# Scaling by W after the adjacency product, hid made in another order, and a new rule for when scatters wait

### What is the reference?

```python
x = x + adj @ (layernorm(x) * W)                      # adj is 3327 x 3327, W has 256 entries
n = layernorm(x)
scores = n @ Wg + bg
top, idx = top_k(scores, 2)
y_e = relu(n @ W1[e] + b1[e]) @ W2[e] + b2[e]         # for the two experts of each row
x = x + sum over the two of softmax(top) * y_e
```

### What does the change do?

W no longer multiplies x ahead of the product: hid is layernorm(x) alone, and each finished row tile of the product is multiplied by W in the operation that scales it. VectorE normalises the even blocks and ScalarE the odd ones, ScalarE makes every high part and GpSimd every low part. The lists that interleave this work with the first row tile are now one for VectorE and one for ScalarE. The adjacency product of a block is three matmuls of 256 columns into one accumulator in place of one of 512 and one of 256. The first two weight units are requested ahead of the stores and waits of the third row tile, and the later ones earlier in the queue's order. Since W must live longer, the slot tables move to other memory. The landing of scatters is counted by parity of the tile; a scatter waits for its predecessor only where the expert changes, by a table made on VectorE in two more steps. The product down does all of its first half before its second.

```diff
-        HIDDEN_BY = [
-            [("stats", 4), ("root", 0), ("pair", 0), ("stats", 6), ("pair", 1), ("stats", 10),
-             ("root", 1), ("pair", 2)],
-            [("pair", 3), ("pair", 4), ("stats", 14)],
-            [("stats", 18), ("root", 2), ("pair", 5), ("pair", 6), ("stats", 20)],
-            [("pair", 7), ("stats", 24)],
-            [("pair", 8), ("stats", NT), ("root", 3), ("pair", 9), ("pair", 10)],
-            [("pair", 11), ("pair", 12), ("pair", 13)]]
+        NORM_BY = [
+            [("stats", 4), ("stats", 6), ("root", 0), ("pair", 0), ("pair", 1), ("stats", 10), ("root", 1),
+             ("pair", 2), ("pair", 3), ("pair", 4), ("stats", 14)],
+            [("stats", 18), ("root", 2), ("pair", 5), ("pair", 6), ("pair", 7), ("pair", 8), ("stats", 20)],
+            [("stats", NT), ("root", 3), ("pair", 9), ("pair", 10)],
+            [("pair", 11), ("pair", 12)],
+            [], []]
+        SPLIT_BY = [
+            [("root", 0), ("pair", 0), ("pair", 1), ("root", 1), ("pair", 2)],
+            [("pair", 3), ("pair", 4), ("root", 2)],
+            [("pair", 5), ("pair", 6), ("root", 3)],
+            [("pair", 7), ("pair", 8)],
+            [("pair", 9), ("pair", 10)],
+            [("pair", 11), ("pair", 12)]]
...
+                        begins = isinstance(i, int) and i == 2
+                        if begins:
+                            unit(r, 0)
+                            unit(r, 1)
                         if not (isinstance(i, int) and i < 2):
                             store_x1(i - 2, s)
+                        if weights and not begins:
+                            unit(r, 2 * s)
+                        if not (isinstance(i, int) and i < 2):
                             sp.wait_ge(x1_st[s], 16 * r)
                             sp.wait_ge(norm2, i - 1)
                         load_rows(sp, xin[:, s, :], x, i, xin_ld[s])
-                        if weights:
-                            for u in (2 * s, 2 * s + 1):
-                                sp.wait_ge(w_lo, 4 * r + u - 2 - 1)
-                                load_weights(r - 1, u)
+                        if weights and not begins:
+                            unit(r, 2 * s + 1)
+
+                def unit(r, u):
+                    sp.wait_ge(w_lo, 4 * r + u - 2 - 1)
+                    load_weights(r - 1, u)
...
                 # ScalarE, for a pair of row blocks
+                    t = 2 * j
+                    act.wait_ge(shift1, part_of(t + 1) + 1)
+                    nc.scalar.activation(x_all[:, t + 1, :], x_all[:, t + 1, :], ACT.Identity,
+                                         bias=shift_x[:, t + 1:t + 2], scale=rstd_x[:, t + 1:t + 2]) \
+                        .then_inc(odd_norm, 1)
+                    act.wait_ge(even_norm, j + 1)
+                    nc.scalar.activation(hid[:, t, 0, :], x_all[:, t, :], ACT.Copy).then_inc(hid_hi, 1)
+                    act.wait_ge(odd_norm, j + 1)
+                    nc.scalar.activation(hid[:, t + 1, 0, :], x_all[:, t + 1, :], ACT.Copy).then_inc(hid_hi, 1)
...
                 # GpSimd
+                for t in range(NT):
+                    pool.wait_ge(hid_hi, t + 1)
+                    nc.gpsimd.tensor_tensor(hid[:, t, 1, :], x_all[:, t, :], hid[:, t, 0, :], ALU.subtract) \
+                        .then_inc(hid_lo, 1)
...
+                step(nc.vector.tensor_tensor(differs[:, 1:TILES], e_f[:, 1:TILES], e_f[:, 0:TILES - 1],
+                                             ALU.not_equal))
+                dve.wait_ge(zcount_set, 1)
+                step(nc.vector.scalar_tensor_tensor(zneed[:, 1:TILES], differs[:, 1:TILES], float(16 * NH),
+                                                    zcount[:, 0:TILES - 1], ALU.mult, ALU.add))
...
                 # VectorE, for a pair of row blocks
-                        nc.vector.scalar_tensor_tensor(x_all[:, 2 * j, :], x_all[:, 2 * j, :],
-                                                       mv_x[:, 2 * j, 0:1], wrow[:, :], ALU.subtract,
-                                                       ALU.mult).then_inc(centred, 1)
-                    if j:
-                        t = 2 * j - 2
-                        dve.wait_ge(even_hi, j)
-                        nc.vector.scalar_tensor_tensor(hid[:, t, 1, :], x_all[:, t, :], rstd_x[:, t:t + 1],
-                                                       hid[:, t, 0, :], ALU.mult, ALU.subtract).then_inc(even_lo, 1)
+                    t = 2 * j
+                    nc.vector.tensor_scalar(x_all[:, t, :], x_all[:, t, :], mv_x[:, t, 0:1], rstd_x[:, t:t + 1],
+                                            ALU.subtract, ALU.mult).then_inc(even_norm, 1)
...
-                    nc.vector.scalar_tensor_tensor(xin[:, s, :], acc[s][:, 0, :], scale, xin[:, s, :], ALU.mult,
-                                                   ALU.add).then_inc(x1a, 1)
+                    nc.vector.scalar_tensor_tensor(acc[s][:, 0, :], acc[s][:, 0, :], 1.0 / (S_ADJ * S_HID),
+                                                   wrow[:, :], ALU.mult, ALU.mult).then_inc(x1a, 1)
                     dve.wait_ge(x1a, i + 1)
-                    nc.vector.scalar_tensor_tensor(xin[:, s, :], acc[s][:, 1, :], scale, xin[:, s, :], ALU.mult,
-                                                   ALU.add).then_inc(x1b, 1)
+                    nc.vector.tensor_tensor(xin[:, s, :], acc[s][:, 0, :], xin[:, s, :], ALU.add).then_inc(x1b, 1)
...
-                        nc.tensor.matmul(acc[s][:, :, :], adjT[:, g % NBUF, 0, b * P:(b + 1) * P],
-                                         hid[:, blk, :, :], start=(blk == 0), stop=False, skip_group_check=True)
-                        last = nc.tensor.matmul(acc[s][:, 1, :], adjT[:, g % NBUF, 1, b * P:(b + 1) * P],
-                                                hid[:, blk, 0, :], start=False, stop=(blk == NT - 1),
-                                                skip_group_check=True)
+                        for n, (av, hv) in enumerate(((0, 0), (0, 1), (1, 0))):
+                            last = nc.tensor.matmul(acc[s][:, 0, :], adjT[:, g % NBUF, av, b * P:(b + 1) * P],
+                                                    hid[:, blk, hv, :], start=(blk == 0 and n == 0),
+                                                    stop=(blk == NT - 1 and n == 2), skip_group_check=True)
...
                 def scatter(t, s):
                     for h in range(NH):
                         pool.wait_ge(y_rdy, NH * t + h + 1)
-                        if h == 0:
-                            need(pool, z_st, 16 * NH * t)
+                        if h == 0 and isinstance(t, int) and t < 3:
+                            need(pool, z_st[1 - s], 16 * NH * ((t + 1) // 2))
+                        elif h == 0:
+                            landed = pool.value_load(zneed[0:1, bass.ds(t, 1)], min_val=16 * NH,
+                                                     max_val=16 * NH * (TILES // 2 + 1))
+                            pool.wait_ge(z_st[1 - s], landed)
...
                 def down_halves(t, s, e, halves):
-                    for c in range(KH):
-                        if c % 2 == 0:
-                            pe.wait_ge(h_lo, KB * t + c // 2 + 1)
-                        w = w2s[:, bass.ds(e, 1), c, :, :].rearrange("p a v d -> p (a v) d")
-                        for h in range(halves):
+                    for h in range(halves):
+                        for c in range(KH):
+                            if h == 0 and c % 2 == 0:
+                                pe.wait_ge(h_lo, KB * t + c // 2 + 1)
+                            w = w2s[:, bass.ds(e, 1), c, :, :].rearrange("p a v d -> p (a v) d")
```

More of the change, by code:

```diff
@@ L155, in gnn_moe @@
         wrow_ld, adj_first = sem("wrow_ld"), sem("adj_first")
-        stats1, mv1, sd1, rstd1, shift1, centred, norm1, times_w, even_hi, odd_hi, even_lo, odd_lo = [
-            sem(s) for s in ("stats1", "mv1", "sd1", "rstd1", "shift1", "centred", "norm1", "times_w",
-                             "even_hi", "odd_hi", "even_lo", "odd_lo")]
+        stats1, mv1, sd1, rstd1, shift1, even_norm, odd_norm, hid_hi, hid_lo = [
+            sem(s) for s in ("stats1", "mv1", "sd1", "rstd1", "shift1", "even_norm", "odd_norm", "hid_hi",
+                             "hid_lo")]
         adj_ld = [sem(f"adj_ld{i}") for i in range(2)]
@@ L175, in gnn_moe @@
         w_sc, w_hi, w_lo = sem("w_sc"), sem("w_hi"), sem("w_lo")
+        zcount_set = sem("zcount_set")
         def need(eng, s, v):
@@ L255, in gnn_moe @@
         KT = -(-N // S)
[L256 to L259, removed]
+        thr, one_e, filled, cum = (pool_w[:, a:a + n] for a, n in ((420, KT), (440, E), (450, E), (460, E)))
+        e_f = pool_w[:, 300:300 + TILES]
+        e_i = pool_w[:, 340:340 + TILES].bitcast(i32)
+        base_i = pool_w[:, 380:380 + TILES].bitcast(i32)
         used_i = pool_w[:, 1920:1921].bitcast(i32)
+        zcount = pool_w[:, 1300:1300 + TILES + 3].bitcast(i32)
```

(54 more changed lines are left out.)

3 lines of the change are left out of this document (removed).

### Where does the old version spend its time?

One profiled execution on the slowest core, in us unless ns is written; L12 is line 12 of the kernel. 1 busy time (PEld: TensorE's weight loads), 2 busy tenths in 40 slices (PEclk: granted clock), 3 DMA queues, 4 the chain that ended last, 5 costly groups with the idle time before them and its releaser, 6 DMA issues. The chain is left out here.

```text
span 701.9 us, 17461 instructions
## 1 busy us (share of the span) xinstructions
PE 633.7 (90%) x4664; PEld 457.8 (65%) x4665; DVE 457.5 (65%) x1254; ACT 307.4 (44%) x563; POOL 276.7 (39%) x299
## 2 busy tenths in 40 slices
PE   1678999999999999999917999999999999999991
PEld 1345766676777677777607777777767777776760
DVE  4964776667667666666553777667677766775771
ACT  3555766767666653333302343233233432333331
POOL 3482556565556532121220234233234332433333
PEclk9899999999999999999957999999999999999996
DMA  8458777878687866465141444444334434443432
GB/s 286 142 183 243 267 257 245 309 221 306 243 299 253 280 224 232 150 223 151 46 160 39 64 78 68 64 60 70 59 62 73 75 58 63 67 76 62 69 45 30
DMA packets 84202, 103.51 MB, mean 147 GB/s; under 512 B 46093, under 2 KB 76363, under 8 KB 80843
## 3 DMA queue, kind: packets, MB, share of 16 engines
q1 hardware_dynamic: 71834, 84.72, 39.6%
q0 software_dynamic: 12064, 17.18, 13.7%
q10 hardware_dynamic: 272, 1.20, 0.6%
HBM read 74.36 MB, written 22.71 MB: 138 GB/s over the span
## 5 line engine op out<-in xcount | busy, mean ns | idle before, releaser
L812 PE MATMUL acc<-hid,adjT 128*128 128x512 f16 x676 | 232.5, 385 | 9.6 <-POOL hid L494 9.6
L814 PE MATMUL acc<-hid,adjT 128*128 128x256 f16 x676 | 186.3, 276 | 0.0
L677 DVE SCALAR_TENSOR_TENSOR adjT<-tp,adjT 128x640 f16<-128x640 f32 (+1 forms) x156 | 114.1, 732 | 82.4 <-ACT adjT L411 81.8
L1104 PE MATMUL tp<-adj_in,w1s 128*128 128x256 f16 (+1 forms) x1488 | 161.4, 265 | 1.8 <-issue 1.6
L1104 PEld LDWEIGHTS tp<-adj_in,w1s 128*128 x1488 | 138.0, 98 | 24.5 <-issue 4.1
L1119 PE MATMUL acc<-w2s,hid 128*128 x456 | 149.9, 379 | 2.2 <-issue 1.2
L986 POOL DMA_INDIRECT out_dram<-adj_in,zi x62 | 98.2, 1584 | 128.5 <-ACT adj_in L952 115.3
L1121 PE MATMUL acc<-w2s,hid 128*128 x456 | 124.4, 273 | 0.0
L411 ACT ACTIVATE adjT<-tp 128x640 f16<-128x640 f32 (+1 forms) x156 | 97.5, 626 | 57.1 <-PE tp L797 56.2
L797 PE MATMUL tp<-ident,adj_in 128*128 128x128 f32 x676 | 102.8, 280 | 20.7 <-DMA adj_in<-in_adj_dram 11.6
L812 PEld LDWEIGHTS acc<-hid,adjT 128*128 128x128 f16 x676 | 68.7, 102 | 74.5 <-issue 14.8
(11 more groups left out here) (124 smaller groups left out, 487.1 us busy)
## 6 DMA issues: line engine op xcount, KB each, us to landing
adj_in<-in_adj_dram SPq DMA_DIRECT2D x24, 1663.5 KB, 9.3
wst<-in_L_ffn_W_dram SPq DMA_DIRECT2D x32, 512.0 KB, 4.8
hid<-in_L_ffn_b_dram SPq DMA_DIRECT2D x31, 128.0 KB, 3.3
out_dram<-xin SPq DMA_DIRECT2D x26, 128.0 KB, 2.8
xin<-in_x_dram SPq DMA_DIRECT2D x25, 128.0 KB, 2.1
x_rows<-w1s POOLq DMA_DIRECT2D x7, 260.0 KB, 4.6
adj_in<-in_adj_dram SPq DMA_DIRECT2D x1, 1455.6 KB, 7.8
x_rows<-x_rows ACTq DMA_DIRECT2D x4, 260.0 KB, 5.0
```

What stands on the lines that cost most here:

```text
L677: nc.vector.scalar_tensor_tensor(adjT[:, g % NBUF, 1, 0:nb * P], tp[g % 2][:, 0:nb * P], S_ADJ, adjT[:, g % NBUF, 0, 0:nb * P], ALU.mult, ...
L812: nc.tensor.matmul(acc[s][:, :, :], adjT[:, g % NBUF, 0, b * P:(b + 1) * P], hid[:, blk, :, :], start=(blk == 0), stop=False, skip_group_c ...
L814: last = nc.tensor.matmul(acc[s][:, 1, :], adjT[:, g % NBUF, 1, b * P:(b + 1) * P], hid[:, blk, 0, :], start=False, stop=(blk == NT - 1), ...
L1104: last = nc.tensor.matmul(h_ps[c // 2][:, c % 2, slots], w, xT[:, s, xv, k, slots], start=(k == 0 and n == 0), stop=(k == KD - 1 and n == 2))
```

### How long did it take before?

| | us |
|---|---|
| median of 3 runs | 701.06 (701.04 to 703.09) |
| the profiled execution's own time | 703.7 |
| its span | 701.9 |
| TensorE busy | 633.7 (90%) |
| VectorE busy | 457.5 (65%) |
| ScalarE busy | 307.4 (44%) |
| GpSimd busy | 276.7 (39%) |

### What was expected?

The prediction took TensorE to bound nearly the whole kernel, with row-tile and expert stages running without a gap. Its sum was 701.06 - 3 - 2 - 4.8 + 1.3 + 0.5 = 693.1 us; it predicted 693.0 us, range 689.5 to 697.5.

### What happened to the run time?

Run time went down by 0.89%.

The changed kernel takes 695.42 us (693.83 to 696.52, 4 runs) against 701.05 us (700.9 to 703.09, 4 runs): a ratio of 0.9911, with a 95% interval of 0.9887 to 0.9936. It is faster by 5.6 us; the forecast was 693.0 us, with 689.5 to 697.5 us as its range. Medians are of all executions of a kernel; the ratios leave out the few that took over 1.5% longer than its fastest.

What follows compares the result with a forecast made beforehand.

Steps and rivals of the forecast that it cites:

- Start: First row tile: of TensorE's 9.6 us wait for the lower half of hid, only 3 us were counted as saved.
- more statistics ahead of the first adjT: First row tile: the change puts more statistics before the first adjT, so the first product comes no earlier.
- the 0.5 us operations of VectorE: First row tile: the change takes one 0.5 us VectorE operation from each of 13 pairs.
- Asking for weights sooner: Third row tile: TensorE's adjT wait lies behind ScalarE waiting for the first weight unit; requesting sooner should return 2 us.
- The one wait that the forecast wanted to remove: Third row tile: TensorE's wait for adjT, behind ScalarE waiting for the first weight unit; 2 us expected back.
- Three matmuls of 256 columns for one of 512 and one of 256: Adjacency product: again 0.33 us a block, with 1.3 us charged for 676 blocks.
- The slower way out: Product: third weight load not hidden, 20 ns a block making 13.5 us, about 705 us in all; slower given 0.03.
- Two more steps in the slot tables: On the path between the row-tile and expert stages: two added steps cost 0.5 us.
- End: Last two scatters: no wait for the previous scatter's landing, acc free for the last tile; they begin 4.8 us sooner.

### Why was the prediction right in its total and wrong in its parts?

The main cause: hid is ready sooner, and the weights are requested soon enough for the rest of the kernel to follow. With only these two parts the kernel took 0.9924 of the time before (0.9897 to 0.9950), about 5 us less. The expert stage's changes alone gave 0.9932 (0.9906 to 0.9958), and all together 0.9911: the gains don't add up, and on top of the other two the expert stage's part measured only 0.1%, within the uncertainty. Why they don't is open; the trace shows one place. Near 417 us TensorE waited 2.40 us, and with the clock lower behind it the 48 matmuls that follow took 7.08 us in place of 5.41. With the expert stage's changes alone it waited 0.15 us there. That the total came out inside the range is luck in part: the start gave 5.7 us more than forecast in the trace, and this loss, a term for the weights that gave nothing and a smaller gain at the end took most of it back.

Start, forecast 3 us. The trace shows 8.7 us of lead at the end of the first row tile. The forecast held that more statistics ahead of the first adjT would leave the first product where it was, and so it did (19.26 us before, 19.05 us after), but it under-sized the rest: all 9.6 us of waiting for hid went, while the waits for adjT in this part grew from 4.8 to 7.8 us. That is 6.6 us of less waiting; the other 2 us fit the clock, by estimate, as it was at its lower level for 10.2 us ahead of this point before and for 3.4 us after. With the old interleaving put back 5.5 us of the lead were left; with VectorE's 13 removed operations put back too, the first row tile ended only 0.76 us later. So the 0.5 us operations of VectorE that the forecast counted were not shown to matter. What remains as the reason for the rest is that GpSimd no longer multiplies by W between two steps of ScalarE; that was not tested by itself.

Asking for weights sooner, forecast 2 us. This is the step that failed. It was sized by one wait of 2.4 us and added to the start as if the two were independent. In the two traces it came to nothing: from the first mark to the second it is 15.99 us before and 16.04 us after. Over the 11.92 us of an undisturbed row tile, that is before the wait of 2.36 us for adjT and some 1.7 us more, while the clock was at its lower level; after, it is two other waits of 1.87 and 1.74 us. Nor is the first wait the same in every execution: in the trace with the expert stage's changes alone it is 0.81 us.

By itself the new order gave nothing (0.9997, 0.9976 to 1.0017), and the new hid by itself gave nothing either (1.0008, 0.9986 to 1.0029). The second in particular had a first row tile 8.8 us ahead and lost it, with ScalarE waiting 31.5 us for weights. Even in its fastest execution TensorE waited 14.4 us for adjT in 12 waits, where with both parts it was 10.8 us in 7. When each weight transfer was cut to half its bytes, the kernel with the new hid alone came to 0.9949 (0.9917 to 0.9981). Together the two parts took 0.9924. The old order put back into the changed kernel cost some 4 us in the median (700.12 us), while its fastest execution took 694.56 us.

So it is shown that the order of requests matters to the new hid. By which wait it does is shown only in part. No ordinary execution of the new hid with the old order and whole transfers was profiled, but one with the halved transfers was (700.31 us). There ScalarE waited 5.13 us for the padding rows to land, TensorE 4.24 us for adjT, and the clock was at its lower level from 57.2 to 63.8 us. That made 6.1 us more between the first two marks than in the fastest execution with whole transfers. The mean granted clocks point the same way: 0.9705 in the median with the new hid alone, 0.976 with both parts. Whether the ordinary executions with whole transfers lose their time at that place, and whether to the padding or to the weights, stays open.

The one wait that the forecast wanted to remove was replaced, not removed, in the changed kernel. The timeline of ScalarE shows it waiting for the transfer of the padding rows to land in place of the weights, and then TensorE's shows the results:

```profile
53.15 1.06 ACT L470 ACTIVATE w1s<-wst 128x1024 f16<-128x1024 f32 x1 [3.44 <-DMA out_dram<-w1s]
```

```profile
55.48 0.66 PE L808 MATMUL tp<-ident,adj_in 128*128 128x128 f32 x4 [1.87 <-DVE adjT L688]
60.98 0.77 PE L808 MATMUL tp<-ident,adj_in 128*128 128x128 f32 x5 [1.74 <-DMA adj_in<-in_adj_dram]
```

The second wait is a price of the new order. In the timeline of SyncE, 1 MB of weights now goes out ahead of the store of x1, whose landing the queue awaits, and adj for the fourth row tile is requested at 53.73 us, some 6 us after its buffer was free (the transposes out of it ended at 47.8 us):

```profile
42.50 1.09 SPq L349 DMA_DIRECT2D wst<-in_L_ffn_W_dram  x2
43.63 0.46 SPq L379 DMA_DIRECT2D out_dram<-xin  x1
53.35 0.33 SPq L221 DMA_DIRECT2D xin<-in_x_dram  x1
53.73 0.43 SPq L221 DMA_DIRECT2D adj_in<-in_adj_dram  x1
```

With the old order put back, this wait was gone.

Three matmuls of 256 columns for one of 512 and one of 256, forecast +1.3 us. A row tile grew by 0.07 us, 1.8 us over 26. The third weight load is hidden but for 3 ns a block; the forecast charged 2 ns, without a row that shows them. The slower way out (20 ns a block, 13.5 us) did not happen.

Two more steps in the slot tables, forecast +0.5 us. From the last mark to the tables' last step it is 11.16 us before and 11.63 us after: 0.47 us.

End, forecast 4.8 us. The direction was right and the size was off. The last tile no longer waits for the landing of the scatter before: with the old order of the product down put back, its scatter started 2.86 us behind that one, when none landed in under 3.6 us. The 1.24 us in which TensorE waited for acc are gone too. But the forecast put the last scatters right behind their rows, and they start 2.20 us behind, because GpSimd now reads the wait's value into a register once the rows are there. The distance from TensorE's last product to that scatter fell from 5.75 to 3.95 us. That makes 1.8 + 1.24 = 3.0 us for the end. In repeated timing the expert stage's changes alone gave 0.7% (0.4 to 0.9), so their worth may be more than the end.

What the forecast didn't have is a slower VectorE. It also took the row tiles as running without a gap. In the weight rows a row tile takes 12.2 us after the change (11.92 to 12.67 us before). This group of VectorE, from 60 to 260 us, before (busy us, mean ns of one):

```profile
L746 DVE TENSOR_TENSOR hot<-iota_e,row 128x16 f32<-128x16 f32 x17 | 4.5, 265 | 0.0
```

and after:

```profile
L757 DVE TENSOR_TENSOR hot<-iota_e,row 128x16 f32<-128x16 f32 x16 | 27.0, 1688 | 0.0
```

The operation is the same and 6 times as long. It is the new order of the weight requests that moves it against GpSimd: in the kernel before with that order alone its mean was 1661 ns, and with the new hid and the old order 166 ns. The timeline of both engines after:

```profile
151.03 2.13 POOL L549 TENSOR_TENSOR w1s<-wst,w1s 128x1024 f32 x1 [0.45 <-ACT w1s L470]
...
151.39 1.80 DVE L757 TENSOR_TENSOR hot<-iota_e,row 128x16 f32<-128x16 f32 x1
```

It begins inside GpSimd's subtraction and ends with it, at 153.2 us. The Trainium skill, "SBUF — State Buffer", section "Who interferes with whom", says that a VectorE instruction with two SBUF inputs contends with a GpSimd instruction that reads SBUF, and that the one issued later blocks until the first is done; the trace agrees. It delays adjT a little: the transposes of the next row group start late by some 0.2 us in each such row tile. That makes at most 3 us in the 14 row tiles. The kernel before lost as much there in another way: its row tiles of up to 12.67 us are gone with the new order, and so are ScalarE's waits for weights (25.6 us in its trace, 1.3 us after). From the second mark to the 17th it is 181.87 us before and 182.84 us after, and the difference of 1.0 us is what the product adds.

### What carries over to other kernels?

Two parts of a change can be worth nothing alone and 5 us together: ahead of adding up terms, ask whether what one part speeds up will run into what the other supplies. Size a wait of TensorE with the clock that it is granted behind it: 3.2 us more of waiting (4.24 against 1.04 us) came with 6.1 us more of time. Where executions of a kernel differ by several us, one trace is not the kernel: two of these kernels were profiled in their fastest execution, 5.6 and 7.4 us under their medians, and only repeated timing showed what the order of requests was worth. A wait that is relaxed by a table costs the read of the table; a read ahead of the data that the queue waits for would hide it, which was not tried here.

### What did the runs show of the hardware?

- TensorE's granted clock was at its lower level (1.2 GHz) from 57.2 to 63.8 us about the end of a wait of 4.24 us, from 418.2 to 421.4 us behind one of 2.40 us and from 62.4 to 65.6 us behind one of 2.36 us, each in another kernel. In the second, 48 matmuls of 256 columns took 7.08 us, against 5.41 us at the full level.
- Reading one value from SBUF into a register on GpSimd's queue took 2.0 us from the row's being ready to the next step (684.31 to 686.30 us), 1.25 us of it with nothing recorded.
- A comparison of 16 values per partition on VectorE took 0.17 us alone and 1.8 us when it began inside a GpSimd subtraction of 2.13 us.
- A third weight load for each block, next to matmuls of 256 columns, cost 3 ns a block (0.07 us in 26 blocks).
